# Loads of attention's and the tail's weights and of the last x tiles moved behind the first expert inputs, and four products of zeros on TensorE

### Which function is being tuned?

```python
x = x + 0.5 * moe(layernorm(x))            # router over 8 experts, top 2, W1 (128x512), relu, W2 (512x128)
x = x + attention(layernorm(x))            # 16 heads of 8, causal, rotary, W_o
x = x + 0.5 * moe(layernorm(x))            # the same mixture of experts
x = x + 0.5 * mxlinear(layernorm(x))       # blocks of 32 rounded to an fp6 grid, 128x128 weight, bias
x = x + scan_block(layernorm(x))           # gated linear scan over tokens, then silu(gate) * up, W_out
x = x + 0.5 * mxlinear(layernorm(x))
```

### What was edited?

The stage `late` keeps only the load of W2 for all experts (`w2r`). The loads of attention's weights and of the tail's (eight DMAs) become a stage of their own, `later`, which comes after the expert input load `zin` number 3. The loads of x tiles 5, 6 and 7 come after `zin` number 2. The scheduler's costs of `xload`, `zero`, `fill` and `late` are changed. TensorE, as soon as the tile `zeros` is set, runs four 128x512 float32 products of zeros into a PSUM bank.

```diff
--- before.py
+++ after.py
@@ -94,6 +94,7 @@
 YR = 5
 QR = 3
 NEG = -1.0e38
+WARM = 4
 SCALE = 8.0 ** -0.5
 QPART, KPART = (0, 0, 1, 1, 0, 2), (0, 1, 0, 1, 2, 0)
 ROWS = 8 * len(QPART)
@@ -115,13 +116,15 @@
             [], 1),
     "split": ("P0.97+0.2 A0.6+0.15 S0.52+4",
             [(0, 1)], 1),
-    "xload": ("S0.63+9",
+    "xload": ("S0.5+5.5",
             [], 1),
-    "zero": ("S1.4+8",
+    "zero": ("S1.7+6",
             [], 1),
-    "fill": ("S2.4+10",
+    "fill": ("S2.9+10",
             [], 1),
-    "late": ("S6.8",
+    "late": ("S0.5+9",
+            [], 1),
+    "later": ("S5",
             [], 1),
     "wquant": ("D0.94+0.15 D1.7+0.15 D0.51+0.15 P0.34+0.2 A0.28+0.15",
             [(3, 4)], 1),
@@ -198,11 +201,13 @@
     if stage == "wquant":
         return [("begin", 0, 3)] if k == 0 else []
     if stage == "xload":
-        return [("begin", 0, 5)]
+        return [("begin", 0, 5)] if u < 3 else [("zin", 2, 0)]
     if stage in ("zero", "fill"):
         return [("begin", 0, 5)]
+    if stage == "later":
+        return [("zin", 3, 0)]
     if stage == "late":
-        return [("xload", NB - 3, 0), ("split", NE - 1, 2)]
+        return [("split", NE - 1, 2)]
     if stage == "split":
         return [("sload", u, 0), ("route", 0, 0)] if k == 0 else []
     if stage == "prep":
@@ -268,7 +273,7 @@
 def network():
 
 
-    counts = {"begin": 1, "first": 1, "xload": NB - 2, "zero": 1, "fill": 1, "late": 1, "sload": NE, "split": NE, "wquant": 1, "prep": 2 * NB, "route": PHASES, "scat": NTILE,
+    counts = {"begin": 1, "first": 1, "xload": NB - 2, "zero": 1, "fill": 1, "late": 1, "later": 1, "sload": NE, "split": NE, "wquant": 1, "prep": 2 * NB, "route": PHASES, "scat": NTILE,
               "bias": 1,
               "wload": NBLK, "zin": len(PAIRS), "hid": NBLK, "res": len(PAIRS), "comb": NTILE, "proj": NB, "stack": NB * NG,
               "maxi": 5 * NB * NG, "mrow": NB * NG, "scor": 5 * NB * NG, "val": NB * NG, "heads": NB, "mxa": NB, "gated": NB,
@@ -680,6 +685,9 @@
 
             def late(_):
                 e.dma_start(w2r[:, :, :], a["w2"]).then_inc(l_w2, 16)
+                yield
+
+            def later(_):
                 e.dma_start(wqk[:, :, :], a["wqk"]).then_inc(l_att, 16)
                 e.dma_start(wv[:, :], a["wv"]).then_inc(l_att, 16)
                 e.dma_start(rot[:, :, :], a["rot"]).then_inc(l_att, 16)
@@ -780,7 +788,7 @@
                 e.dma_start(out[b], xs[:, b, :, :]).then_inc(s_out, 16)
                 yield
 
-            follow("S", {"begin": begin, "sload": sload, "split": split, "xload": xload, "zero": first_fill, "fill": later_fill, "late": late, "wload": wload, "zin": zin, "res": res, "proj": proj, "stack": stack,
+            follow("S", {"begin": begin, "sload": sload, "split": split, "xload": xload, "zero": first_fill, "fill": later_fill, "late": late, "later": later, "wload": wload, "zin": zin, "res": res, "proj": proj, "stack": stack,
                          "mrow": mrow, "mxb": mxb})
             w.wait_ge(s_out, 16 * NB)
             e.nop()
@@ -1081,6 +1089,9 @@
                 t.then_inc(*t_ga.step(b, "o"))
                 yield
 
+            w.wait_ge(*p_init.at(0, "zero"))
+            for _ in range(WARM):
+                mm(bank[POOL_BANKS[0]][:, :], zeros[:, 0, :], zeros[:, 4:8, :], True, True)
             follow("P", {"prep": prep, "split": split, "route": route, "zin": zin, "hid": hid, "res": res, "proj": proj,
                          "maxi": maxi, "mrow": mrow, "scor": scor, "val": val, "heads": heads, "wquant": wquant,
                          "mxa": mx(0), "mxb": mx(1), "gated": gated})
```

### Where does the old version spend its time?

The page is one execution under the profiler, slowest core; times in us unless marked ns, Lnnn a source line. Parts: engine busy times, 40 slices in busy tenths (PEclk is TensorE's granted clock), DMA queues, the critical chain, the costliest instruction groups (busy, mean ns, idle before and its releaser), DMA issues.

```text
span 955.4 us, 23206 instructions
## 1 busy us (share of the span) xinstructions
PE 842.1 (88%) x7505; PEld 614.1 (64%) x7505; DVE 620.0 (65%) x1906; ACT 551.9 (58%) x1230; POOL 658.1 (69%) x843
## 2 busy tenths in 40 slices
PE   4469799989999999999999999999997998786684
PEld 3259799847665755665576556568975997354454
DVE  7620245384697888589998767973535445677675
ACT  3444345345766676665867666676663556744662
POOL 2889695998883268688625896962699984875442
PEclk9669889979999999999999999999999999886797
DMA  8777567845653524543444434434533771101001
GB/s 314 278 246 220 150 180 206 237 128 159 187 145 100 153 86 121 162 134 105 120 133 134 118 112 117 111 85 117 160 96 96 224 217 48 36 23 39 0 1 44
DMA packets 116279, 127.64 MB, mean 134 GB/s; under 512 B 14779, under 2 KB 84667, under 8 KB 116038
## 3 DMA queue, kind: packets, MB, share of 16 engines
q1 hardware_dynamic: 107974, 109.38, 39.0%
q0 software_dynamic: 8192, 16.79, 5.9%
HBM read 85.35 MB, written 40.39 MB: 132 GB/s over the span
## 4 chain that ended last, share of the span: by engine, by line
PE 55%; POOL 16%; DVE 13%; ACT 7%; issue 6%; DMA 2%; SPq 0%; POOLq 0%; DVEq 0%; ACTq 0%
PE bank L793 50%; POOL z_scratch L1689 7%; PE bank L805 5%; POOL small L1680 5%; DVE sm_m L1313 3%; ACT P L1564 2%; POOL yg L1702 1%; ACT zb L1477 1%; POOL sm_f L1664 1%; ACT P L1477 1%; POOL P L1724 1%; ACT tb L1477 1%; DMA Qs<-q_scratch 1%; POOL sm_p L1664 1%; DVE xs L1254 1%
## 5 line engine op out<-in xcount | busy, mean ns | idle before, releaser
L1313 DVE TENSOR_REDUCE sm_m<-bank 128x4 f32<-128x512 f32 (+2 forms) x320 | 204.3, 682 | 46.7 <-PE bank L793 42.9
L1564 ACT ACTIVATE P<-bank 128x512 f32<-128x512 f32 x320 | 173.5, 598 | 35.6 <-PE bank L793 35.2
L793 PE MATMUL bank<-w2r,hb 128*128 x1360 | 187.9, 282 | 0.0
L793 PE MATMUL bank<-zt,wt 128*128 128x128 f32 x1360 | 183.4, 285 | 1.8 <-ACT P L1564 0.7
L793 PEld LDWEIGHTS bank<-zt,wt 128*128 128x128 f32 x1360 | 167.9, 198 | 13.7 <-issue 5.5
L1724 POOL TENSOR_SCALAR_AFFINE_SELECT P<-P 128x256 f32<-128x256 f32 (+1 forms) x320 | 114.1, 373 | 84.9 <-ACT P L1564 80.8
L1689 POOL DMA_INDIRECT z_scratch<-zb,pos x128 | 133.7, 1045 | 51.2 <-DVE pos L1236 26.2
L793 PEld LDWEIGHTS bank<-w2r,hb 128*128 128x128 f32 x1360 | 165.6, 192 | 2.0 <-issue 0.3
L1523 ACT ACTIVATE hb<-bank 128x512 f32<-128x512 f32 x170 | 100.6, 595 | 91.3 <-PE bank L793 91.3
L1702 POOL DMA_INDIRECT yg<-y_scratch,pos x128 | 132.2, 1033 | 23.9 <-issue 19.8
L1680 POOL TENSOR_TENSOR small<-small 128x4 f32<-128x4 f32 x137 | 144.3, 1053 | 3.2
(11 more groups left out here) (219 smaller groups left out, 1401.4 us busy)
## 6 DMA issues: line engine op xcount, KB each, us to landing
wt<-w_scratch SPq DMA_DIRECT2D x170, 256.0 KB
zin<-z_scratch SPq DMA_DIRECT2D x82, 128.0 KB
y_scratch<-yt SPq DMA_DIRECT2D x82, 128.0 KB
q_scratch<-qpart SPq DMA_DIRECT2D x48, 128.0 KB
k_scratch<-kpart SPq DMA_DIRECT2D x48, 128.0 KB
Ks<-k_scratch SPq DMA_DIRECT2D x64, 96.0 KB
Qs<-q_scratch SPq DMA_DIRECT2D x64, 96.0 KB
z_scratch<-P SPq DMA_DIRECT2D x6, 512.0 KB, 7.7
```

Source lines behind the costliest of these rows:

```text
L793: return e.matmul(o, lhs, rhs, start=start, stop=stop, **kw)
L1313: e.tensor_reduce(to, of, AX.X, ALU.max, negate=True).then_inc(*d_max.step(i, f"m{s_}"))
L1564: e.activation(P[:, (2 * i + s_) % PR, :], shared("scor", i, 0, s_), ACT.Exp, scale=SCALE).then_inc(*a_sc.step(i, f"e{s_}"))
```

### What were the times without the change?

| | |
|---|---|
| median of 3 runs | 958.14 us (957.35 to 961.29) |
| profiled execution | 957.2 us, span 955.4 us |
| busy share of the span | PE 88%, POOL 69%, DVE 65%, ACT 58% |
| chain that ended last | PE 55%, POOL 16%, DVE 13%, ACT 7%, issue 6%, DMA 2% |
| PE busy, 0 to 60 us | 24.6 us of 60 |
| PE busy, 60 to 100 us | 40.0 us of 40 |
| PE busy, 100 to 120 us | 14.4 us of 20 |
| DMA engines' busy share, 40 to 50 and 50 to 60 us | 0.92, 0.80 |
| granted TensorE clock, 0 to 30, 40 to 60, 70 to 100 us | 1.00, 0.50, 1.00 of full |

### What happened to the run time?

The kernel needs nearly the same time, 0.42% less.

The kernel after takes 954.47 us (median of 6 runs, 953.64 to 955.43) beside 958.07 us of the kernel before on the same chip: ratio 0.9958, 95% interval 0.9945 to 0.9972, which is 2.7 to 5.3 us less; the medians differ by 3.6 us. Its profiled execution took 953.64 us, with a span of 951.9. The helper for matmuls is now L801, that for transposes L813, the root on GpSimd L1675, the scatters L1700, the gathers L1713.

A forecast was written before the change was run, and what follows sets the result against it. Until 106 us it saw a chain over all engines, then scatters beside expert products, with paired scatters setting the end; about 3 us from these plus 3 of saved wait gave 6: 952.0 us, range 943 to 961.

The forecast's parts named there:

- What sets the end of that phase: End of the phase running until 106 us: set by 24 paired scatters on GpSimd that end at 106.5 us.
- The 7.3 us of "issue": Behind the 24 paired scatters: 7.3 us of waiting for the norm of tile 7, of which the new order saves some.
- a start about 7 us earlier: First expert blocks: TensorE starts them about 7 us earlier through three effects of the change, not all of it counting.
- 3 us by the scatters: End of the phase: the 24 paired scatters move only by the zeros and tile 5 terms, about 3 us.
- 3 us by the order: Wait behind the paired scatters: the new order of engines saves, say, another 3 us of its 7.3.
- The products of zeros: Head of the kernel: run while TensorE is otherwise idle, they take about 1.5 us off the chain to the first scatter.
- Tile 5's root out of the first scatters: First scatters on GpSimd: tile 5 can no longer be normed among them, saving its 1.04 us root and a gap, about 1.3 us.
- The 2.4 MB: Queue ahead of the first expert input: x tiles 5 to 7 and eight weight loads leave it, 4 us off 9.9.
- Moved loads can hold up expert weights: Expert weight loads: moved loads delay them, one of two named ways to slower, about 964 us; chance of slower 0.15.

### Why was the prediction right in sum and wrong in one of its steps?

The forecast was 952.0 us (943 to 961), faster at 0.54; measured were 954.47 us beside 958.07, 3.6 us less for a forecast 6. The direction holds and the time lies in the range; the gain is 0.6 of the forecast one. At 0.42% it lies within the 0.5% to which the forecast gave only 0.31, with an interval (0.28 to 0.55%) that reaches across that bound. The step that failed is what ends the phase: the prediction had it set by scatters on GpSimd, and it is set by TensorE.

**The main cause.** The change takes 2.4 MB of loads (eight weight loads and x tiles 5 to 7) out of the DMA queue ahead of the first expert inputs, so that TensorE makes its first expert product at 53.94 us where it was 60.03. From there the profile shows no wait of its products until it has made all products of that phase and starts the logits that follow (102.6 us, was 107.5), and behind those logits come, one after the other, the statistics of x tile 7 on VectorE, its root on GpSimd and the first gather of results: 109.0 us, was 115.0. With the loads back in their old places and no products of zeros, but the new order on all engines, the first product is at 60.7, the first gather at 115.3, and the time at 0.9996 (0.9982 to 1.0010) of the kernel before. With the loads moved, and still no products of zeros, the first product is at 54.9, the first gather at 109.0 and the time at 0.9972 (0.9954 to 0.9991). These two kernels differ in the places of the loads alone; run on the same chip they took 957.92 and 954.37 us, and resampling their times gives a ratio of 0.9963 (0.995 to 0.999). The zeros alone brought nothing (1.0009, 0.9995 to 1.0023), nor did the eight weight loads moved alone in the old order (1.0011, 0.9997 to 1.0025). So the moved loads, together with the new order, are the cause.

**What sets the end of that phase: wrong.** The prediction held that the second phase's 24 paired scatters on GpSimd set it, so that TensorE's earlier start would not all count and only what moves the scatters would, plus some of the wait behind them. The runs show the reverse. With the zeros taken out the scatters ended 1.3 us later (105.8 beside 104.5) and the first gather did not move from 109.02. With the order alone changed they ended 0.7 us earlier than before and the first gather came 0.3 later. In all eight kernels that were run the first gather starts a fixed time behind the start of the logits of x tile 5, 7.49 us in the old order and 6.40 in the new one, to 0.01 us, while the time since the scatters' end goes from 2.5 to 9.6 us. The 7.3 us of "issue" behind the last scatter were not slack that a new order would save, but GpSimd waiting, through VectorE, for TensorE. TensorE's earlier start passes on for the most part: 6.1 us at the first product (a start about 7 us earlier was forecast), 4.9 at the logits. The new order adds 1.1 us, where the forecast had it save 3: it splits the logits of the two tiles, and 3.6 us instead of 4.7 pass between the first logits and the statistics of tile 7. That makes the 6.0 us at the first gather. The forecast's 3 us by the scatters and 3 us by the order come to the same 6, but that is luck: the scatters' end moved by 2.0 us and set nothing.

**The products of zeros: right at the head, wrong in what they bring.** About 1.5 us was forecast; 16 logit products took 1.94 us where they took 3.42, and the first scatter came 1.1 us earlier. The granted clock reads 1.00 over the first 30 us of the kernel before, and 0.91 from 8 to 14 us in the kernel after, yet a product took 0.21 us in the first and 0.12 in the second; here what the engine had done before tells more than that column. By the Trainium skill, "TensorE: Matmul & The Clock Gate", section "What's actually happening", the slow state is the default and activity releases it; the trace agrees, as eight logit products took 1.03 us behind a busy stretch and 16 took 3.42 us behind an idle one. Alone, the zeros brought the first gather 0.6 us forward and the time to 1.0009 (0.9995 to 1.0023) of the kernel before. They shorten the way to the scatters, behind which the first expert input then waits for the load of W2: it was issued only 0.4 us earlier (53.31, was 53.71).

**Tile 5's root out of the first scatters: right.** About 1.3 us was forecast. With the order alone changed the last of them ended 1.9 us earlier (46.5, was 48.4), the root among what left. It brought no time either, for the same reason: the first expert input was issued at 54.4 us, was 53.7.

**The 2.4 MB: right in kind, other in detail.** 4 us were taken off the 9.9 between the last scatter's issue and TensorE's transposes; 2.5 went. Nearly all of it is in the time from the issue of the first input to its transposes (2.2 us, was 4.6), which belongs to the eight weight loads: with them moved alone it is 2.6 us. The 5.2 us between the last scatter and the issue of that input stayed. They belong to the load of W2, which lands 1.2 us sooner after its issue (9.5 us, was 10.7) and starts 1.9 us earlier (40.69, was 42.63) because the expert weights' trip through the scratch ends earlier without the x tiles (the write of b1 behind it at 32.19, was 34.59). With W2 moved behind the second expert input, the wait is 1.3 us and the time 0.9930 (0.9908 to 0.9953) of the kernel before. By the Trainium skill, "DMA: Bandwidth & Descriptors", section "Queues, rings and completion order", a transfer's count on its semaphore lands only after every earlier write of that DMA engine, across its queues. The trace agrees as far as W2 goes: its landing (its issue plus the profile's time to landing, as 40.7 + 9.5 us in the kernel after) and the issue of the first input fall together, at 53.3 and 53.7 us in the kernel before, 50.2 and 50.5 in the kernel after, 54.5 and 54.4 with the new order alone, 54.1 and 54.3 with the tiles loaded early again, although the last scatter had ended at 48.4, 45.3, 46.5 and 46.2 us. In the three other kernels with W2 ahead the input is issued 0.2 to 0.9 us behind that landing. It is not every load ahead that counts: in the kernel before all eight weight loads were issued before the last scatter's issue ended, and seven of them landed behind the first input's issue (that of `wo` at 44.9 + 10.7 = 55.6 us, beside 53.7). Whether the scatter's count waits for W2's writes or its packets queue behind W2's, the runs do not tell apart.

**Moved loads can hold up expert weights: seen, in the old order.** The prediction named this as a way to slower. With the eight loads moved in the old order, right behind the fourth input, TensorE started 2.0 us earlier but lost 1.2 to a wait for expert weights whose loads stood behind the eight, and the time was 1.0011 (0.9997 to 1.0025). The new order has the five next expert weight loads ahead of them, and no such wait. With it, the zeros, and the x tiles loaded early, the first product is at the same 58.1 us and the time 0.9959 (0.9943 to 0.9974). That the place of the eight loads makes this difference, and not the rest of the order, is argued and not shown.

**From 6.0 to 3.6 us.** Behind the first gathers the lead shrinks and grows between 2.5 and 6.0 us, with phases of another order. In the run with the order alone the gathers of the six phases stood between 2.3 us earlier and 1.3 later than before and the last sum of the mixture 0.4 earlier, so the order is neutral as a whole; the profile of the kernel after without zeros, the same order, ended 6.3 us ahead, and that with tiles 5 to 7 early 0.5. Single profiles differ there by more than the loss. So do the executions of one kernel: the kernel before took 954.66 us in one, at a mean granted clock of 0.953, and 960.33 in another, at 0.945. Which wait takes the 2.4 us is open. Open is also how the gain divides between the eight weight loads and the x tiles: with the tiles loaded early again the first gather led by only 2.7 us, yet the time was 0.9959 (0.9943 to 0.9974), 4.0 us less than that of the kernel before.

### What carries over to other kernels?

Where two engines end a phase within a few microseconds of each other, follow the wait behind the later one to its last releaser before giving its length away: here "7.3 us of issue" on GpSimd was a chain VectorE, TensorE. A load that nobody needs yet costs where something small waits behind it; look for the large transfer whose landing coincides with the small one's end. When moving loads, keep them behind the next loads that the busy engine needs. A gain at the head of a program counts only as far as the slowest of the parallel paths moves.

### What did the runs show of the hardware?

- The wait for the last of 16 scatters ended 5.2 us after its issue had ended with a 2 MB load ahead of it on the DMA engines, and 1.3 us after with that load issued later.
- Four 128x512 float32 products of zeros took 5.79 us from 1.85 us on; behind them 128x8 products ran at 0.12 us each, where without them they took 0.21, although the profile gives the granted clock as 1.00 for the first 30 us of the kernel before.
